# Attention's weighted sums: four heads together, key tile by key tile, in a decoder block on eight cores

**Profile.** One profiled execution on the slowest core, in us unless ns is written; L12 is line 12 of the kernel. 1 busy time (PEld: TensorE's weight loads), 2 busy tenths in 40 slices (PEclk: granted clock), 3 DMA queues, 4 the chain that ended last, 5 costly groups with the idle time before them and its releaser, 6 DMA issues.

```text
span 139.1 us, 2413 instructions; the slowest of 8 cores (134.1 to 139.1 us)
## 1 busy us (share of the span) xinstructions
PE 103.8 (75%) x856; PEld 71.9 (52%) x856; DVE 94.6 (68%) x271; ACT 73.6 (53%) x141; POOL 40.5 (29%) x65
## 2 busy tenths in 40 slices
PE   0135717994099388489979999899999858888990
PEld 0124215543044377375756677566757457766760
DVE  0758070689979888996817949937685468699940
ACT  0000536649969667995473575943545411566460
POOL 6004752302047771109904303003990020000000
PEclk9999975799758968965589999999999999999999
DMA  3658741999999940000000000000000000000002
GB/s 86 132 123 227 164 174 21 268 261 137 182 309 257 226 162 0 0 0 7 0 0 0 0 0 7 0 0 0 5 0 0 0 0 5 2 0 0 0 14 85
DMA packets 7910, 9.93 MB, mean 71 GB/s; under 512 B 1828, under 2 KB 6852, under 8 KB 7892
## 3 DMA queue, kind: packets, MB, share of 16 engines
q1 hardware_dynamic: 5556, 8.14, 24.0%
q10 hardware_dynamic: 2144, 0.98, 3.2%
q0 software_dynamic: 192, 0.59, 1.2%
HBM read 9.44 MB, written 0.26 MB: 70 GB/s over the span
## 4 chain that ended last, share of the span: by engine, by line
PE 35%; DVE 24%; issue 12%; DMA 8%; ACT 8%; POOL 5%; ACTq 4%; POOLq 0%; DVEq 0%
DMA row_d<-in_g_init 8%; PE banks L1191 5%; PE banks L1488 4%; PE banks L1252 3%; PE banks L1469 3%; PE banks L1267 3%; PE banks L1453 2%; POOL row_h L456 2%; PE banks L1451 2%; ACTq L470 2%; POOL rc L381 2%; DVE arena L879 2%; PE banks L1325 2%; ACT arena L549 2%; DVE am L886 2%
## 5 line engine op out<-in xcount | busy, mean ns | idle before, releaser
L1191 PE MATMUL banks<-ones 128*128 128x128 bf16 x248 | 19.4, 237 | 6.1 <-DVE arena L879 2.1
L1191 PEld LDWEIGHTS banks<-ones 128*128 128x128 bf16 x248 | 16.4, 107 | 8.5 <-DVE arena L879 2.3
L1488 PE MATMUL banks<-arena,V 100*32 100x128 f32 x128 | 16.9, 275 | 0.1
L612 ACT ACTIVATE arena<-banks 100x512 f32<-100x512 f32 (+1 forms) x17 | 9.7, 572 | 13.5 <-PE banks L1469 13.4
L1488 PEld LDWEIGHTS banks<-arena,V 100*32 100x32 f32 x128 | 12.7, 109 | 3.1 <-issue 3.0
L381 POOL TENSOR_TENSOR rc<-r,halfpow 128x1 f32<-128x1 f32 (+3 forms) x6 | 5.9, 977 | 27.9 <-DVE r L874 10.7
L603 ACT ACTIVATE arena<-arena,mn 128x400 f32<-128x400 f32 (+1 forms) x17 | 10.6, 624 | 6.1 <-DVE mn L1108 6.1
L1108 DVE CUSTOM_DVE_ANT_0 arena<-banks,masktail 128x400 f32<-128x400 f32 (+1 forms) x17 | 9.6, 565 | 5.7 <-PE banks L1453 5.2
L1469 PE MATMUL banks<-ident,arena 128*100 128x128 f32 (+1 forms) x68 | 11.2, 288 | 0.0
L496 ACT ACT_TABLE_LOAD x1 | 1.3, 1283 | 15.6 <-issue 15.6
L1469 PEld LDWEIGHTS banks<-ident,arena 128*100 128x100 f32 (+1 forms) x68 | 7.0, 134 | 3.6 <-issue 2.0
(11 more groups left out here) (237 smaller groups left out, 251.9 us busy)
## 6 DMA issues: line engine op xcount, KB each, us to landing
staged<-in_w SPq DMA_DIRECT2D x4, 1024.0 KB, 18.7
row_h<-in_b SPq DMA_DIRECT2D x1, 512.0 KB, 13.3
row_h<-in_ln_g SPq DMA_DIRECT2D x1, 512.0 KB, 13.7
row_h<-in_ln_b SPq DMA_DIRECT2D x1, 512.0 KB, 16.2
Krow<-in_k SPq DMA_DIRECT2D x1, 400.0 KB
V<-in_v SPq DMA_DIRECT2D x1, 400.0 KB
KTtail<-in_kT SPq DMA_DIRECT2D x1, 400.0 KB, 22.1
X<-in_x SPq DMA_DIRECT2D x1, 384.0 KB, 5.0
```

What stands on the lines that cost most here:

```text
L612: A.activation(ET[0:kw, i % 2, 0:b - a, 0:n], bank(4 + i % 2)[0:kw, 0:(b - a) * P].rearrange("p (a n) -> p a n", n=P)[:, :, 0:n], ACT.Copy ...
L1191: M(bank(i)[:, 0:P], ones16[:, :], ones16[:, :], start=True, stop=True)
L1488: last = M(o, v[:, h * DH:(h + 1) * DH], ET[0:kw, i % 2, j - a, :], start=first, stop=final)
```

**Timings so far.**

- device time, median of 3: 141.39 us (140.82 to 142.3)
- profiled execution, its own time: 141.63 us
- its span on the slowest core: 139.1 us (cores 134.1 to 139.1)
- TensorE busy: 103.8 us (75%), 856 matmul records
- VectorE busy: 94.6 us (68%)
- ScalarE busy: 73.6 us (53%)
- GpSimd busy: 40.5 us (29%)
- TensorE's weighted sums, first to last: 70.8 to 110.1 us
- granted clock, 75 to 110 us: 1.00

**Reference program.**

```python
H = 8
Q = _split_heads(query, H) * depth ** (-0.5)         # depth 32
k_mem, v_mem = jnp.split(memory, 2, axis=2)
K = _split_heads(k_mem, H)
V = _split_heads(v_mem, H)
logits = jnp.einsum('bhqd,bhkd->bhqk', Q, K) + b[0]
mask = seq_mask.astype(jnp.float32)[:, None, None, :]
logits = logits + -1e+30 * (1.0 - mask)
weights = jax.nn.softmax(logits, axis=-1)
out = jnp.einsum('bhqk,bhkd->bhqd', weights, V)
...
x = x + _L0_xattn_ref(_layernorm(x, axis=-1), ctx_2048, ...)
x = x + _L0_ffn_ref(_layernorm(x, axis=-1), ...)
x = x + _L1_xattn_ref(ctx_2048, _layernorm(x, axis=-1), mask_BxS2_ik0, L1_xattn_b)
x = x + _L1_ffn_ref(_layernorm(x, axis=-1), ...)
```

**Patch.** In the 400-key branch the weighted sums of four heads are issued together. Inside such a group the order is key tile by key tile, and in each key tile one matmul for each of the four heads, so that neighbouring matmuls write different quarters of the columns. The groups are units 0 to 3, 4 to 7, 8 to 11, and 12, 13, 14, 16. The first three are issued in two halves of two key tiles, at the iterations 6 and 7, 10 and 11, 14 and 15 of TensorE's loop; the last whole, at iteration 19. The halo's sum stays alone, at iteration 18. The transposed weights of eight units are kept, in the space of two weight matrices that are no longer needed, instead of those of two. A group signals once when it is done, where each unit did so. Tile 0's result is taken one unit later on VectorE (12 for 11) and on TensorE (13 for 12).

```diff
--- before.py
+++ after.py
@@ -228,7 +228,9 @@
         assert general_end <= hidden_end
         at[0] = hidden_end
         Sc_tail, Ex_tail = shared(2, LIVE_TAIL * KW), shared(2, LIVE_TAIL * KW)
-        ET = shared(2, LIVE_TAIL, P)
+        ET_all = shared(2, LIVE_TAIL, P)
+
+        ET_tail = staged[:, 0:2, :].rearrange("p a (s j n) -> p (a s) j n", s=4, j=LIVE_TAIL)
         zq = shared(NT, D)
         attT, att, atth = shared(DK, P), shared(D), shared(D)
         UNITS = TILES * HEADS + 1
@@ -300,6 +302,12 @@
 
             mine = [(h, t) for t in range(TILES) for h in range(HEADS)]
             return mine[:HALO_AT] + [(None, HALO)] + mine[HALO_AT:]
+
+
+        together = ((0, 1, 2, 3), (4, 5, 6, 7), (8, 9, 10, 11), (12, 13, 14, 16))
+        turned_at = {HALO_AT: 0, **{u: q % 2 * 4 + i for q, us in enumerate(together) for i, u in enumerate(us)}}
+
+        taken = {HALO_AT: 3, **{u: q - 1 for q, us in enumerate(together) for u in us}}
 
         def chunks(nkt):
 
@@ -591,6 +599,7 @@
                 us, cs = units(), chunks(nkt)
                 ngroup = len(cs)
                 Sc, Ex = (Sc_tail, Ex_tail) if nkt == LIVE_TAIL else (Sc_all, Ex_all)
+                ET = ET_tail if nkt == LIVE_TAIL else ET_all
 
                 between = [(0, lambda: rounded2(1)), (3, lambda: turned2(1)), (7, lambda: queries_turned(1)), (9, lambda: last_weight_abs(0)), (10, lambda: last_weight_abs(1)),
                            (11, lambda: turned2(HALO))]
@@ -607,9 +616,12 @@
                     for c, (a, b) in enumerate(cs):
                         i = u * ngroup + c
                         act.wait_ge(sem["ET_ps"], i + 1)
-                        if i >= 2:
+                        slot = turned_at[u] if nkt == LIVE_TAIL else i % 2
+                        if nkt == LIVE_TAIL and taken[u] > 0:
+                            act.wait_ge(sem["pv_ps"], taken[u])
+                        elif nkt != LIVE_TAIL and i >= 2:
                             act.wait_ge(sem["pv_ps"], i - 1)
-                        A.activation(ET[0:kw, i % 2, 0:b - a, 0:n], bank(4 + i % 2)[0:kw, 0:(b - a) * P].rearrange("p (a n) -> p a n", n=P)[:, :, 0:n], ACT.Copy).then_inc(sem["ET"], 1)
+                        A.activation(ET[0:kw, slot, 0:b - a, 0:n], bank(4 + i % 2)[0:kw, 0:(b - a) * P].rearrange("p (a n) -> p a n", n=P)[:, :, 0:n], ACT.Copy).then_inc(sem["ET"], 1)
                 if nkt == KT:
                     for _, piece in between:
                         piece()
@@ -1086,7 +1098,7 @@
                            (12, lambda: second(HALO)), (12, lambda: row_norm(HALO, X2, "X2", 3, bn3, mv3, r3)), (13, lambda: queries(HALO)), (13, lambda: weight_scale(3)), (14, halo_queries),
                            (16, lambda: weight_clip(3))]
 
-                late = [(11, lambda: weighted(0)), (12, lambda: inverted(0)), (14, lambda: third(0)), (15, lambda: row_norm(0, X3, "X3", 1, bn4, mv4, r4))]
+                late = [(12, lambda: weighted(0)), (12, lambda: inverted(0)), (14, lambda: third(0)), (15, lambda: row_norm(0, X3, "X3", 1, bn4, mv4, r4))]
                 dve.wait_ge(sem["maskneg"], 1)
                 if nkt == KT:
                     for _, piece in between:
@@ -1413,11 +1425,12 @@
 
             def attend(nkt, kw):
                 us, cs = units(), chunks(nkt)
+                ET = ET_tail if nkt == LIVE_TAIL else ET_all
                 ng = len(cs)
 
                 between = [(3, lambda: turned2(1)), (4, lambda: down(1)), (7.5, lambda: query_parts(1)), (11, lambda: turned2(HALO)),
                            (12, lambda: down(HALO)), (13, lambda: weight_sum(3)), (14, halo_queries)]
-                late = [(12, lambda: weighted_rows(0))]
+                late = [(13 if ng == 1 else 12, lambda: weighted_rows(0))]
                 if nkt == KT:
                     for _, piece in between:
                         piece()
@@ -1477,16 +1490,33 @@
                     a, b = cs[c]
                     i = u * ng + c
                     pe.wait_ge(sem["ET"], i + 1)
+                    slot = turned_at[u] if nkt == LIVE_TAIL else i % 2
                     for j in range(a, b):
                         v = (V if nkt == LIVE_TAIL else Vall)[0:kw, j, :]
                         first, final = j == 0, j == nkt - 1
                         if h is None:
-                            last = M(bank(3)[0:n, 0:D], ET[0:kw, i % 2, j - a, 0:n], v, start=first, stop=final)
+                            last = M(bank(3)[0:n, 0:D], ET[0:kw, slot, j - a, 0:n], v, start=first, stop=final)
                         else:
 
                             o = bank(PV_BANK[t])[h % 4 * DH:(h % 4 + 1) * DH, h // 4 * P:(h // 4 + 1) * P]
-                            last = M(o, v[:, h * DH:(h + 1) * DH], ET[0:kw, i % 2, j - a, :], start=first, stop=final)
+                            last = M(o, v[:, h * DH:(h + 1) * DH], ET[0:kw, slot, j - a, :], start=first, stop=final)
                     last.then_inc(sem["pv_ps"], 1)
+                def weigh_together(four, tiles):
+
+                    pe.wait_ge(sem["ET"], four[-1] + 1)
+                    for j in tiles:
+                        for u in four:
+                            h, t = us[u]
+                            o = bank(PV_BANK[t])[h % 4 * DH:(h % 4 + 1) * DH, h // 4 * P:(h // 4 + 1) * P]
+                            last = M(o, V[0:kw, j, h * DH:(h + 1) * DH], ET[0:kw, turned_at[u], j, :], start=j == 0, stop=j == LIVE_TAIL - 1)
+                    if tiles[-1] == LIVE_TAIL - 1:
+                        last.then_inc(sem["pv_ps"], 1)
+
+                def all_weighed(count):
+                    pe.wait_ge(sem["pv_ps"], count)
+                    pe.sem_inc(sem["att"], 1)
+
+                sums = {6: (0, (0, 1)), 7: (0, (2, 3)), 10: (1, (0, 1)), 11: (1, (2, 3)), 14: (2, (0, 1)), 15: (2, (2, 3)), 19: (3, (0, 1, 2, 3))}
                 for u in range(len(us) + 3):
                     for at_u, piece in between + late:
                         if at_u == u:
@@ -1502,7 +1532,16 @@
                     for at_u, piece in between:
                         if at_u == u + 0.5:
                             piece()
-                    if 0 <= u - 3 < len(us):
+                    if ng == 1:
+                        if u in sums:
+                            q, tiles = sums[u]
+                            weigh_together(together[q], tiles)
+                        if u == HALO_AT + 3:
+                            weigh(u - 3, 0)
+                            all_weighed(4)
+                        elif u in (11, 19):
+                            all_weighed({11: 2, 19: 5}[u])
+                    elif 0 <= u - 3 < len(us):
                         weigh(u - 3, ng - 1)
                         if us[u - 3] in ((None, HALO), (HEADS - 1, 0), (HEADS - 1, TILES - 1)):
                             pe.wait_ge(sem["pv_ps"], ng * (u - 2))
```

**Estimate beforehand.** TensorE was taken to set the pace through attention, ScalarE being the next floor. Gains of 1.0 and 2.1 us made 3.1, less 0.7 for ScalarE's floor and surfacing waits: 2.4 us, so 139.0 us, range 136.3 to 142.0.

**After the run.** New time over old: 1.0231, so slower.

The kernel became slower: 144.09 us (median of 4, 143.53 to 147.81) against 141.10 us for the kernel before, a ratio of 1.0231 with a 95% interval of 1.0126 to 1.0336. The forecast was 139.0 us. In this document medians and ranges are over all executions and the ratios are of the fast ones alone, without those in which one die ran longer at a lower clock (147.81 us is one).

The account below looks back on a forecast made before the run.

Parts of the forecast that it names:

- units 8 to 11: Attention units 8 to 11: no gain, since TensorE already waits 0.67 us for VectorE at 90.05, after its weight clipping.
- milder form: Slower side: TensorE, less busy, is granted a lower clock between groups; no time given; slower by over 1% had chance 0.19.
- the size of the overlap: Weighted sums: one head's second record overlaps the next head's first, no more; sixteen units cost 8.5 instead of 16.9 us.
- ahead of unit 8: Units 3 to 7: about 1 us gained, as tile 1's queries come off a VectorE chain.
- Units 11 to 16: Iterations 11 to 15: five sums (5.3 us) become three half groups (3.2 us), a gain of 2.1 us.
- The end: After the halo's sum: a whole group for one head's sum loses 1.1 us, paid back by earlier arrival.
- other waits: Whole attention stretch: 0.7 us taken off the gain for ScalarE's floor and waits that surface.
- an overlap of all four quarters: Weighted sums: if all four column quarters overlapped, the gain would be about 5 us.
- Quarters do not overlap: Strongest slower way: half groups cost 6.4 instead of 5.3, 2 us net at the end; about 144.2 us; slower side 0.19.

**Why the prediction was wrong.**

**The main cause.** The change made the sums 3.4 times as fast, and a good part of the time saved turned into waiting, in or just behind which the granted clock fell from 2.4 to 1.2 GHz. At the turn of the halo's hidden rows (ahead of unit 11 of the 17 attention units) TensorE waited 3.28 us for VectorE where it had waited 0.67; in four of eight cores the stretch from unit 11 to unit 16 then took 17.1 us instead of 12.8. With 54 unused matmuls put into that one wait, the kernel took 140.52 us against 143.61 without them on the same chip (medians), and the stretch took 11.03 or 11.04 us in every core, at a clock of 1.00. That the clock is the cause of the longer stretch is shown; how much a single execution loses depends also on a second fall behind unit 16 and on falls ahead of unit 4, which the kernel before has too.

The Trainium skill, "TensorE: Matmul & The Clock Gate", section "HAM oscillation — how this bites in real kernels", describes a kernel whose bursts of matmuls are cut by waits for data, so that the next burst starts cold. The windows of core 0 here agree: 0.81 in the slice of the wait, then 0.50 for five slices.

**Step that failed: the saved time ahead of a wait was put at nothing, and the lower clock had no price.** The prediction counted units 8 to 11 as "nothing", because TensorE already waits for VectorE there. The stretch did stay at 7.33 us, but the time taken from its sums (three of 0.99 us became one half group of 0.58) went into the wait. The prediction had a less busy TensorE with a lower clock only as a "milder form" of the way to the slower side, without a time. It was the strongest way: the stretch from unit 11 to 16 took 17.1 us at a mean clock of 0.53 and 11.03 us at 1.00, so the fallen clock costs up to 6.1 us where the faster sums gain 1.7.

**Step that failed: the size of the overlap.** The prediction took the overlap to be two-fold, because the two records of a product stay in one quarter. It is 3.4-fold: 36 ns a record against 124. With the groups issued head by head, so that four records of one quarter stand in a row, a half group still took 0.60 us against 0.58, so the reason given was wrong too. The Trainium skill, "TensorEngine Tiling (Array Packing)", section "Theoretical Speedup", has up to 4 times for a dimension of at most 32; the 3.4 here agrees. The loss did not need this larger overlap, as far as the runs tell: an estimate from the times above (0.67 + 3 x 0.99 - 0.99) gives a wait of 2.65 us for a two-fold overlap, and with three quarters of the sums' records taken out of the kernel before, that wait was 2.6 us in three cores and the clock fell to 0.50 in it.

**The sum of the stages: close at full clock, in part by luck.** With unused matmuls in four waits, the stretch from unit 4 to the matmul that reads the halo's sum is 9.36 + 7.33 + 11.03 + 3.70 + 3.45 = 34.9 us, against 9.56 + 7.33 + 12.76 + 3.97 + 3.38 = 37.0 before: 2.1 us, where 2.4 were forecast. By term: ahead of unit 8 the forecast was 1.0 and the gain 0.2, since TensorE waits there for the copied queries of tile 1 (1.21 us in the changed kernel, the scores' matmul waiting for ScalarE's copy). Units 8 to 11: nothing, as forecast. Units 11 to 16: 1.7 for 2.1, although the measured overlap takes 5 x 0.99 - 3 x 0.58 = 3.2 us off the sums there. The end: 0.2 for 0. The forecast allowed for 0.7 us of other waits, and for an overlap of all four quarters it would have been a gain of about 5 us; an overlap set too low and waits set too low cancelled. That kernel's 139.07 us is also near the forecast, but its ratio to the kernel before, 0.9941 (0.9832 to 1.0049), does not exclude no gain.

**The rival that was priced fell.** "Quarters do not overlap" gave 144.2 us (its own terms, 1.1 and 2 us on 141.4, add up to 144.5), close to the measured 144.09, for the wrong reason: they overlap, and the grouping together with the overlap costs nothing that can be seen at full clock (unit 16 to the halo's reader 7.15 us, 7.35 before).

**What stays open.** Why one core lost nothing between units 11 and 16 (12.41 us against 12.76) and others 4.4 us was not tested. In the cores with little loss there (1, 2 and 6) the clock rose again after one slice of 3 us or two at 0.50, in the others after four or five; their instructions are the same. How much of the 3.0 us between the two kernels comes from each fall of the clock in the core that ends last was not separated either.

**What to carry to other kernels.**

When an engine with a granted clock gets less work, look up every place where it already waits: the saved time can be added to the wait, and what follows may run at half speed. Price that by rows at either clock, then fill the wait or shorten it from the side of the engine that is waited for: moving 2.4 us of VectorE work behind the awaited piece cut the kernel from 144.1 to 140.4 us (on two chips, whose kernel before took 141.1 and 140.6), of which 2.2 us is the shorter wait itself, and 54 unused matmuls there were worth 3.1 us on one chip. Neither made the kernel faster than the one before by more than the spread: 140.40 us for 140.59, and 140.52 us for 141.20.

**What the runs showed of the hardware.**

- Matmuls in different column quarters overlap 3.4-fold: 16 records of 100 x 32 weights and 128 fp32 columns that alternate in pairs in 0.58 us, for 8 in one quarter in 0.99. Runs of 4 records in one quarter overlap with the next as well (0.60 us for 16). Runs of 8 overlap less: 2.43 us busy for 32 records, 76 ns each, against 1.08.
- Once fallen, the clock can stay low under much work: core 0 of the changed kernel was busy for 3.00 us of each 3 us slice from 93 to 102 us, at 0.50.
- The clock falls behind shorter waits too: with three quarters of the sums' records taken out of the kernel before, it went to 0.50 on core 0 about 1 us behind a wait of 1.4 us, and the kernel was no faster (142.56 us; 140.59 for the kernel before).
